# A gated cross-attention and expert block: loads, semaphores and weight splits of the first steps put in another order

**Trace summary.** How to read it: one execution, slowest core, us unless ns; L and a number is a source line. 1 busy time by engine, 2 the same in 40 slices (tenths; PEclk the granted TensorE clock), 3 DMA queues, 4 the chain that set the end, 5 groups by cost and what they waited for, 6 DMA issues and landing times.

```text
span 550.6 us, 13244 instructions
## 1 busy us (share of the span) xinstructions
PE 480.9 (87%) x5095; PEld 392.8 (71%) x5095; DVE 435.0 (79%) x789; ACT 372.3 (68%) x657; POOL 170.9 (31%) x194
## 2 busy tenths in 40 slices
PE   3346668899999999999999886789999999999994
PEld 2234547788888888888887775658888888888882
DVE  1725897898889888898888855178888988988997
ACT  3426547578878878778786754387776777776772
POOL 2613416444664456644565314040000000000000
PEclk9998898899999999999999998799999999999997
DMA  7910000000000000000000000027100240040030
GB/s 205 316 48 15 16 3 15 14 3 17 17 16 16 1 18 15 18 13 5 2 3 1 2 3 1 1 49 148 57 2 0 59 115 0 18 153 0 0 76 19
DMA packets 20990, 20.41 MB, mean 37 GB/s; under 512 B 6485, under 2 KB 14354, under 8 KB 20930
## 3 DMA queue, kind: packets, MB, share of 16 engines
q1 hardware_dynamic: 20090, 19.28, 13.4%
q0 software_dynamic: 128, 0.20, 0.2%
q10 hardware_dynamic: 720, 0.20, 0.2%
HBM read 18.56 MB, written 1.11 MB: 36 GB/s over the span
## 4 chain that ended last, share of the span: by engine, by line
PE 76%; DVE 10%; ACT 7%; SPq 5%; issue 2%; DMA 1%; DVEq 0%; ACTq 0%
PE ps_t L848 11%; PE ps_q L836 8%; PE ps_q L838 8%; PE ps_q L837 8%; PE ps_y L871 5%; PE ps_t L836 4%; PE ps_t L837 4%; PE ps_t L838 4%; PE ps_s L938 3%; PE ps_s L962 3%; PE ps_s L837 3%; PE ps_s L838 3%; PE ps_s L836 3%; ACT a_kT L468 2%; PE ps_s L887 2%; PE ps_x L972 2%
## 5 line engine op out<-in xcount | busy, mean ns | idle before, releaser
L778 DVE TENSOR_TENSOR hid_lo<-hid,hid_hi 128x512 fp32r<-128x512 f32 x128 | 90.0, 706 | 19.9 <-ACT hid_hi L555 17.5
L547 ACT ACTIVATE hid<-ps_s,cols 128x512 f32<-128x512 f32 x64 | 44.0, 689 | 23.4 <-PE ps_s L838 21.1
L547 ACT ACTIVATE hid<-ps_t,cols 128x512 f32<-128x512 f32 x64 | 44.1, 689 | 21.5 <-PE ps_t L838 21.5
L836 PE MATMUL ps_q<-hid_hi,w_hi 128*128 128x512 f32 x128 | 50.9, 398 | 0.4 <-DVE hid_lo L778 0.3
L837 PE MATMUL ps_q<-hid_lo,w_hi 128*128 128x512 f32 x128 | 50.7, 396 | 0.0
L838 PE MATMUL ps_q<-hid_hi,w_lo 128*128 128x512 f32 x128 | 50.4, 394 | 0.0
L848 PE MATMUL ps_t<-cst,a_qk 128*128 128x128 f32 x256 | 36.0, 286 | 13.8 <-DVE a_qk L633 10.3
L416 POOL TENSOR_TENSOR y_v<-y_mv,eps 128x4 f32<-128x4 f32 x3 | 0.6, 200 | 145.8 <-DVE y_mv L748 145.8
L555 ACT CAST hid_hi<-hid 128x512 fp32r<-128x512 f32 x64 | 39.8, 622 | 5.7 <-ACT hid L547 0.4
L375 POOL TENSOR_TENSOR b_sh<-b_sh,b_rs 128x1024 f32<-128x1024 f32 x16 | 30.4, 1902 | 40.7 <-DVE b_rs L625 40.7
L848 PEld LDWEIGHTS ps_t<-cst,a_qk 128*128 128x128 f32 x256 | 29.4, 146 | 18.1 <-ACT a_qT L455 13.1
(11 more groups left out here) (185 smaller groups left out, 1394.7 us busy)
## 6 DMA issues: line engine op xcount, KB each, us to landing
gate_rows<-gates_dram SPq DMA_DIRECT2D x32, 256.0 KB, 6.6
w_whole<-in_L_ffn_w_dram SPq DMA_DIRECT2D x1, 2048.0 KB, 9.9
x_in<-in_x_dram SPq DMA_DIRECT2D x16, 64.0 KB, 1.8
m_in<-in_mask_BxSxS_if_dram SPq DMA_DIRECT2D x32, 32.0 KB, 2.2
c_in<-in_ctx_dram SPq DMA_DIRECT2D x15, 64.0 KB, 1.9
out_dram<-y_all SPq DMA_DIRECT2D x3, 256.0 KB, 2.4
wqkv_whole<-in_L_ffn_Wq_dram SPq DMA_DIRECT2D x1, 512.0 KB, 3.5
wqkv_whole<-in_L_ffn_Wk_dram SPq DMA_DIRECT2D x1, 512.0 KB, 4.4
```

The costliest lines, as they stand in the source:

```text
L547: act.activation(hid[:, k % RING, :], hid_bank(k), ACT.Gelu_apprx_tanh, bias=cols[:, ROW_B1 + k:ROW_B1 + k + 1]).then_inc(hid_done, 1)
L778: dve.tensor_tensor(hid_lo[:, k % RING, :], hid[:, k % RING, :], hid_hi[:, k % RING, :].bitcast(F32), ALU.subtract).then_inc(lo_done, 1)
L836: pe.matmul(o, l_hi, r_hi, start=start, stop=False)
```

**Timings so far.**

- time, median of 3 runs: 552.96 us (552.74 to 553.1)
- time of the profiled execution: 552.41 us
- its span: 550.6 us
- PE busy: 480.9 us, 87%
- DVE busy: 435.0 us, 79%
- ACT busy: 372.3 us, 68%
- POOL busy: 170.9 us, 31%
- moved by DMA: 20.41 MB, mean 37 GB/s
- chain that ended last: PE 76%, DVE 10%, ACT 7%, SP's queue 5%

**Computes.**

```python
# x, ctx: (32, 64, 128); mask: (32, 64, 64), all ones
x = x + tanh(g_xattn) * cross_attention(layernorm(x), ctx, mask, ...)   # 16 heads of 8
x = x + tanh(g_ffn)   * ffn(layernorm(x), ...)

def ffn(x):
    h = layernorm(x, ln_g, ln_b)
    q, k, v = h @ Wq, h @ Wk, h @ Wv               # 128 -> 1024, 16 heads of 64
    q, k = l2norm(q) * q_scale, l2norm(k) * k_scale
    out = softmax(causal(q @ k.T * 10)) @ v @ Wo
    h = layernorm(out, ln_g, ln_b)
    gate = softmax(h @ gate_w + gate_b)            # 8 experts, all of them computed
    hid = gelu(h @ w1[e] + b1[e])                  # 128 -> 512
    moe = sum_e gate[e] * (hid @ w2[e] + b2[e])    # 512 -> 128
    return layernorm(moe, ln_g, ln_b)
```

**Modification.**

- x, context and mask have a semaphore pair each (`x_ins`, `c_ins`, `m_ins`); each reader waits only on what it reads. Tile 0's x is the first transfer.
- The start waits on three cross-attention weights and the constants; the fourth (`xwo`) is loaded later and turned in step 1. The tanh of the gates, with the table loads around it, goes from ScalarE's start into step 1; the gate scalars are loaded by GpSimd.
- Loads of tile 1 are issued before wq, wk and wv. w1, w2 and wo are no longer loaded before tile 2: each step t from 1 loads one expert of w1, each step t from 3 one expert of w2, behind the loads of tile t + 2.
- w1 and w2 are split one expert (a quarter of a former piece) per step: casts in steps 4 to 11 (w1) and 8 to 15 (w2), subtractions in steps 5 to 12 and 9 to 16.
- The subtraction of the QKV weights and the fp32r copies of the identity and the causal mask go from step 1 into step 2, the scaling of g and b from step 1 into step 3.
- GpSimd makes `x_keep` after `xk_m` and `xq_m`, and both halves of `h` at the beginning of its step. The next load waits for `x_biased` alone. The loop of SyncE is written out.

```diff
 (SyncE)
-            sp.dma_start(cst[:, :], consts).then_inc(xw_in, 16)
-            sp.dma_start(x_in[:, 0, :], x_t[0:P]).then_inc(inputs_in[0], 16)
+            sp.dma_start(x_in[:, 0, :], x_t[0:P]).then_inc(x_ins[0], 16)
+            sp.dma_start(cst[:, :], consts).then_inc(xw_in, 16)
             sp.dma_start(xw[:, 0, :], xwq).then_inc(xw_in, 16)
...
+            sp.dma_start(xw[:, 3, :], xwo).then_inc(xwo_in, 16)
+            load(1)
             for j, w in enumerate((wq, wk, wv)):
                 sp.dma_start(wqkv[:, j, :], w).then_inc(wqkv_in, 16)
-            load(1, 1)
-            sp.dma_start(w1_whole[:, :, :].rearrange("p (e c) f -> p e (c f)", e=E),
-                         w1.rearrange("e d f -> d e f")).then_inc(w1_in, 16)
-            sp.dma_start(wo_s[:, :, :], wo.rearrange("(c p) d -> p c d", p=P)).then_inc(small_in, 16)
             sp.dma_start(gate_ws[:, :], gate_w).then_inc(small_in, 16)
-            sp.dma_start(w2_whole[:, :, :], w2.rearrange("e (c p) d -> p (e c) d", p=P)).then_inc(w2_in, 16)
-            with sp.Fori(0, TILES // 2 - 1) as j:
-                i = 2 * j
-                for p in range(2):
-                    sp.wait_ge(s["x_biased"], i + (p + 1))
-                    sp.wait_ge(s["x_turned"], i + (p + 1))
-                    load(i + (p + 2), p)
+            for t in range(TILES - 2):
+                sp.wait_ge(s["x_biased"], t + 1)
+                load(t + 2)
+                if t == 1:
+                    sp.dma_start(wo_s[:, :, :], wo.rearrange("(c p) d -> p c d", p=P)).then_inc(small_in, 16)
+                if 1 <= t <= E:
+                    sp.dma_start(w1_whole[:, expert(t - 1), :]..., w1[t - 1]).then_inc(w1_in[t - 1], 16)
+                if 3 <= t < 3 + E:
+                    sp.dma_start(w2_whole[:, expert(t - 3), :], w2[t - 3]...).then_inc(w2_in[t - 3], 16)
 (ScalarE, start)
-            act.wait_ge(tanh_in, 32)
-            act.activation(tanh_g[:, :], gates_in[:, :], ACT.Tanh).then_inc(setup_tanh, 1)
-            act.wait_ge(setup_dve, 4)
             act.preload_act_table_set("natural_log_exp_and_others")
-            act.wait_ge(setup_T, 1)
-            act.copy(flat(xwT), ps_s[:, 0, :]).then_inc(setup_xwT, 1)
+            act.wait_ge(setup_dve, 4)
 (ScalarE, step, after xk_T and xq_T)
-                if static == 1:
+                if t == 1:
+                    act.wait_ge(setup_T, 3)
+                    act.copy(xwT[:, 3, :], ps_s[:, 1, 0:P]).then_inc(setup_xwT, 1)
+                    act.wait_ge(tanh_in, 32)
+                    act.activation(tanh_g[:, :], gates_in[:, :], ACT.Tanh).then_inc(setup_tanh, 1)
+                    act.preload_act_table_set("natural_log_exp_and_others")
                     high(wqkv_hi, wqkv, slice(0, 3), wqkv_in, 48, wqkv_high)
 (ScalarE, step, after x_rstd)
+                if t == 0:
+                    act.wait_ge(setup_T, 1)
+                    act.copy(xwT[:, 0:3, :].rearrange("p a b -> p (a b)"), ps_s[:, 0, 0:3 * P]).then_inc(setup_xwT, 1)
 (ScalarE, end of the step)
-                if static == 1:
-                    high(w1_hi, w1_whole, slice(0, H), w1_in, 16, w1_high)
-                if static == 2:
-                    high(w1_hi, w1_whole, slice(H, NK), w1_in, 16, w1_high)
-                    high(w2_hi, w2_whole, slice(0, H), w2_in, 16, w2_high)
-                if static == 3:
-                    high(w2_hi, w2_whole, slice(H, NK), w2_in, 16, w2_high)
+                if 4 <= t < 4 + E:
+                    high(w1_hi, w1_whole, expert(t - 4), w1_in[t - 4], 16, w1_high)
+                if 8 <= t < 8 + E:
+                    high(w2_hi, w2_whole, expert(t - 8), w2_in[t - 8], 16, w2_high)
 (VectorE, step, after x_mx)
+                if t == 2:
+                    low(wqkv_lo, wqkv, wqkv_hi, slice(0, 3), wqkv_high, 1, wqkv_low)
+                    dve.tensor_copy(ident_r[:, :], ident).then_inc(setup_causal, 1)
+                    dve.tensor_copy(causal_r[:, :, :], ...).then_inc(setup_causal, 1)
+                if has(t, 0):
+                    landed(dve, x_ins, t)
                     dve.bn_stats(x_stat[:, :], x_in[:, at[0], :]).then_inc(s["x_stats"], 1)
 (VectorE, step, after xv_m)
-                if static == 1:
+                if t == 1:
                     output_bias()
-                    (tg_g, tg_b, ident_r, causal_r and low(wqkv_lo, ...))
 (VectorE, end of the step)
-                if static == 3:
-                    low(w1_lo, w1_whole, w1_hi, slice(0, H), w1_high, 1, w1_low)
-                if static == 4:
-                    low(w1_lo, w1_whole, w1_hi, slice(H, NK), w1_high, 2, w1_low)
-                    low(w2_lo, w2_whole, w2_hi, slice(0, H), w2_high, 1, w2_low)
-                if static == 5:
-                    low(w2_lo, w2_whole, w2_hi, slice(H, NK), w2_high, 2, w2_low)
+                if t == 3:
+                    (tg_g, tg_b)
+                if 5 <= t < 5 + E:
+                    low(w1_lo, w1_whole, w1_hi, expert(t - 5), w1_high, t - 4, w1_low)
+                if 9 <= t < 9 + E:
+                    low(w2_lo, w2_whole, w2_hi, expert(t - 9), w2_high, t - 8, w2_low)
 (TensorE)
-            pe.wait_ge(xw_in, 16 * 5)
-            for j in range(4):
+            pe.wait_ge(xw_in, 16 * 4)
+            for j in range(3):
                 last = pe.transpose(ps_s[:, 0, j * P:(j + 1) * P], xw[:, j, :], ident)
             last.then_inc(setup_T, 1)
-            pe.wait_ge(setup_xwT, 1)
 (TensorE, step 1, after turn_rows)
+                    pe.wait_ge(xwo_in, 16)
+                    pe.transpose(ps_s[:, 1, 0:P], xw[:, 3, :], ident).then_inc(setup_T, 1)
```

More of the change, by code:

```diff
@@ L205, in gated_block @@
         tanh_in, xw_in, rows_in, bcast_in = sem("tanh_in"), sem("xw_in"), sem("rows_in"), sem("bcast_in")
-        wqkv_in, w1_in, w2_in, small_in = sem("wqkv_in"), sem("w1_in"), sem("w2_in"), sem("small_in")
-        inputs_in = [sem(f"inputs_in{p}") for p in range(2)]
+        wqkv_in, small_in, xwo_in = sem("wqkv_in"), sem("small_in"), sem("xwo_in")
+        w1_in, w2_in = ([sem(f"{n}{e}") for e in range(E)] for n in ("w1_in", "w2_in"))
+        x_ins, c_ins, m_ins = ([sem(f"{n}{p}") for p in range(2)] for n in ("x_ins", "c_ins", "m_ins"))
         setup_T, setup_cols, setup_xwT, setup_tanh = sem("setup_T"), sem("setup_cols"), sem("setup_xwT"), sem("setup_tanh")
-        setup_dve, setup_late = sem("setup_dve"), sem("setup_late")
+        setup_dve, setup_late, setup_causal = sem("setup_dve"), sem("setup_late"), sem("setup_causal")
         wqkv_high, w1_high, w2_high = sem("wqkv_high"), sem("w1_high"), sem("w2_high")
@@ L238, in hold, with done, landed, places @@
                 eng.sem_inc(passed, 1)
[L240 to L270, removed]
+        def done(eng, product, value):
+            if value > 0:
+                eng.wait_ge(s[product], min(value, TILES))
+        def landed(eng, sems, tile, each=1):
+            eng.wait_ge(sems[tile % 2], 16 * each * (tile // 2 + 1))
+        def places(t):
+            return {k: t + 1 - k for k in range(8)}, [(t + k) % 2 for k in range(LAGS)]
+        def has(t, k):
+            return 0 <= t - k < TILES
+        def expert(e):
+            return slice(e * (FF // P), (e + 1) * (FF // P))
         def hid_bank(k):
@@ L286, in _, with load @@
         def _(sp):
[L287 to L290 removed]
+            def load(t):
+                p = t % 2
+                sp.dma_start(x_in[:, p, :], x_t[t * P:(t + 1) * P]).then_inc(x_ins[p], 16)
+                sp.dma_start(c_in[:, p, :], c_t[t * P:(t + 1) * P]).then_inc(c_ins[p], 16)
                 for h in range(2):
[L292 removed]
+                    sp.dma_start(m_in[h * S:(h + 1) * S, p, :, :], m_t[:, 2 * t:2 * t + 2, :]).then_inc(m_ins[p], 16)
+            sp.dma_start(x_in[:, 0, :], x_t[0:P]).then_inc(x_ins[0], 16)
             sp.dma_start(cst[:, :], consts).then_inc(xw_in, 16)
[L296 removed]
             sp.dma_start(xw[:, 0, :], xwq).then_inc(xw_in, 16)
[L298 to L300 removed]
             for r, v in ((ROW_BQ, xbq), (ROW_BK, xbk), (ROW_BV, xbv), (ROW_G, ln_g), (ROW_B, ln_b)):
@@ L353, in _, with body @@
         def _(pool):
+            for j, v in enumerate((g_xattn, g_ffn)):
+                pool.dma_start(gates_in[:, j:j + 1], v.partition_broadcast(P)).then_inc(tanh_in, 16)
             for tile, v in ((bo_b, xbo), (g_b, ln_g), (b_b, ln_b), (gate_bb, gate_b)):
                 pool.dma_start(tile[:, :], v.partition_broadcast(P)).then_inc(bcast_in, 16)
[L358 to L361, removed]
+            def body(t):
+                n, at = places(t)
+                if has(t, 7):
+                    done(pool, "b_scaled", n[7])
                     pool.tensor_copy(h_hi[:, bass.ts(t - 7, P)], b_hT[:, :]).then_inc(s["h_high"], 1)
-                if static == 1:
[L364 to L370, removed]
+                    done(pool, "h_high", n[7])
                     pool.tensor_tensor(h_lo[:, bass.ts(t - 7, P)], b_hT[:, :], h_hi[:, bass.ts(t - 7, P)].bitcast(F32),
```

(122 more changed lines are left out.)

157 lines of the change are left out of this document (77 added, 80 removed).

**Estimate beforehand.** The fill was taken as bound by transfers, then by conversions on the chain of waits, with TensorE binding from about 128 us. 553.0 - 13.3 gained + 2.8 given back = 542.5 us, range 538 to 547 us.

**After the run.** Slower: a run takes 1.3% more time than it did.

The changed kernel takes 559.14 us (median of four runs, 558.36 to 560.75) where the kernel before takes 552.85 us in the same comparison; the ratio is 1.0129, with a 95% interval of 1.0112 to 1.0146. The profiled execution took 560.75 us, with a span of 558.8 us against 550.6.

A forecast was written before the change was run, and what follows sets the result against it.

The forecast's parts named there:

- The start: Fill of the tile pipeline: earlier transfers and conversions taken off the chain of waits gain about 13.3 us all together.
- tile 2's earlier transfer: Tile 2's x no longer queues behind expert weights; its VectorE statistics start at about 27.3 us, not 30.55, gaining 3.3 us.
- half-sized conversions that leave steps 1 to 5: Casts and subtractions leaving the early chain of waits: gains of 2.4, 0.8, 1.2, about 4.0 and about 1.6 us.
- The cost of the small pieces: Steps 4 to 16: 16 casts of about 0.45 us and 16 subtractions of about 0.55 give back 2.8 us in all.
- The one late product that I did allow for: Steps 8 to 12, with two pieces each: ScalarE reaches the copy for TensorE's next transposes too late, 0.5 us per step.
- The way to a slower kernel that was named: Tightly coupled steps put every small piece on the chain in full: 16 us against 13.3 gained, 555.7 us; chance of slower 0.04.

**Why the prediction was wrong.**

The forecast was 542.5 us, some 10 us faster; the kernel took 559.1 us, 6.3 us slower than the 552.85 us beside it.

**The start: right in kind, 2.2 us too high.** I forecast 13.3 us from tile 2's earlier transfer and from half-sized conversions that leave steps 1 to 5. The stretches up to step 7 are 2.6 + 8.5 = 11.1 us shorter. Tile 2's statistics start at 27.98 us where 27.3 was estimated and 30.55 was measured before. The waits described below are already in steps 5 and 6: with them removed, by moving the casts, the same stretches are 14.2 us shorter, close to the forecast, though the second of them ran at a clock of 0.95 and not of 0.91 as before.

**The cost of the small pieces: this term failed, 19.3 us instead of 2.8.** I had reasoned that from step 7 TensorE is busy 70.92 of 72 us, so ScalarE (58.63) and VectorE (64.42) have room for 0.45 to 1.1 us more in each step. This reads a busy share as room at any place in the step. There was room, but not where the cast was put: it stands directly ahead of the logarithm and exponential that make a_r, the reciprocal norm of k, for which VectorE waits. The one late product that I did allow for, a copy for TensorE's next transposes, is not the one that cost the time. The pieces themselves are also longer than a quarter of the former ones, 0.61 us for a cast and 0.68 for a subtraction where I had 0.45 and 0.55, which is small beside the rest.

**The main cause.** The cast at the end of ScalarE's step delays a_r by some tenths of a microsecond. On VectorE a_qk (k times that norm) waits for it, and so does what follows, a_n, the normalized rows that the QKV projections read. GpSimd's scaling of a_qT, the transposed q, is not delayed: it hangs on another VectorE product, b_rs, the reciprocal of the softmax's sums, and begins 2.18 or 2.19 us after that in every step from 5 of both kernels but one (2.49 us). So in step 12 a_n reaches its turn 2.20 us after b_rs instead of 1.84, just after GpSimd has begun instead of just before, and waits for all of it: 1.96 us instead of 0.46. TensorE then idles, VectorE becomes the limit, and the 8-column gates fall behind GpSimd's subtraction of the row maxima x_mx from x_sh: 1.89 us instead of 0.22. (Before, GpSimd is still busy with a_lo as x_mx ends, and the gates slip in ahead; now it has sat idle for 0.76 us and starts at once.) By their recorded lengths, summed over steps 7 to 17, a_n and gates are 10.2 + 10.5 = 20.7 us longer than before, in a stretch that is 19.3 us longer. Three runs show that this is the cause, and not only a companion, and a fourth clears the rest of the change:

- with the casts moved to a gap earlier in ScalarE's step and nothing else changed, the kernel took 541.4 us, 17.8 us less, and a_n was back at 0.46 us (of the 20.9 us between the two traces 16.0 lie in the steps from 7 to 17, 3.1 ahead of them, 1.8 behind them);
- with the casts in place but GpSimd's two long instructions, the scaling of a_qT and the subtraction that makes x_sh, cut in quarters, so that there is less to wait for, it took 545.4 us, with a_n at 0.68 us;
- with one copy of 0.55 us that nothing reads at this place in twelve steps of the kernel before, that kernel took 571.8 us instead of 551.4, with a_n at 1.91 us;
- with the loads and splits of w1 and w2 put back and all else as changed, it took 552.9 us, as before (ratio 1.0005, 0.9984 to 1.0025): GpSimd's new order, the semaphores and the tanh by themselves neither cost nor bring anything that could be measured.

The chain of the changed kernel shows the new limit: in step 12 it hardly leaves VectorE, and enters ScalarE just for the casts and a_r (start us, us, what):

```profile
207.95 1.03 ACT w_hi L427 x2
...
209.22 0.22 ACT a_r L435
...
209.47 1.22 DVE a_qk L621
210.69 1.87 DVE a_n L625
...
215.54 1.81 DVE gates L653
```

**The way to a slower kernel that was named** in the prediction had the small pieces costing their own time in full, 16 us, and ended at 555.7 us. Its side was right and its mechanism was not: with the casts moved, all sixteen casts and sixteen subtractions are still there, and the same eleven steps take 194.2 us, 3.3 us more than the 190.9 of the kernel before. That is close to the 2.8 us forecast for pieces without collisions, and that kernel, at 541.4 us, is the one that the forecast of 542.5 described; 1.8 us of its gain in the trace lie behind the steps, where nothing was changed.

**What the trace before would have shown.** The kernel before already had such waits, which I did not look for: its a_n took 1.78 us in step 4, where it came 0.19 us behind a_qT, and 0.46 us in each step from 5, where it came 0.34 us ahead; its gates took 1.19 us in steps 18 and 19, behind a_qT. So the spare time ahead of a loss of 1.5 us was 0.34 us, less than one cast (0.61 us), and the mean of a_n of 535 ns against a shortest of 346 hinted at it. A sentence like "there is room on ScalarE" has to be checked against such a margin.

**What to carry to other kernels.**

When a small piece of work is put into the step of a software pipeline, ask which instruction waits for the one behind it, and by how much that one may be late; a busy share of 81% (ScalarE here) says nothing about it. Put it where its engine idles (the same casts ahead of the square of k cost little) and not in front of a short chain between two engines. If a VectorE instruction grows in busy time while its work did not, put its start and end beside GpSimd's: one that started just behind a GpSimd instruction and ended with it was waiting for it here, and cutting the GpSimd instruction in pieces, here for 23% more of its time, bounds what can be lost.

**What the runs showed of the hardware.**

A wait of VectorE for GpSimd shows in the profile as busy time of the VectorE instruction, with no idle time before it. The loser ends 0.01 to 0.09 us after the GpSimd instruction in the changed kernel (0.14 or 0.15 us for a_n as scalar_tensor_tensor), however small it is: gates of 8 columns took 1.89 us. A start 0.02 us later is enough to lose, by the recorded starts even one 0.01 or 0.02 us earlier (a_n in steps 14 and 16 of the changed kernel, 2.00 us each), while 0.11 us earlier won (steps 8 and 15). GpSimd's instruction then took 1.97 and 1.99 us instead of 1.90. At the smallest distances it is a toss: in one step of the run with a_n and gates in another form, gates started 0.03 us behind x_sh as in the steps around it, but took 0.15 us, and x_sh 1.96. It is the same for tensor_scalar, for scalar_tensor_tensor and for tensor_tensor when all they read is in SBUF (1.96, 2.02 and 1.89 us); the reductions x_mx and a_ss kept their 1.2 us in every kernel, though GpSimd was at work during up to 1.0 us of them. The Trainium skill (SBUF — State Buffer, "Who interferes with whom") has both: the shared pair of ports as a lock held for a whole instruction, and reductions that on this chip never contend for it. What I had not expected is how far it reaches: on TensorE-bound steps of 17.35 us in the kernel before, one added copy of 0.55 us on ScalarE turned into 2.18 us per step.
